# Projection of the attention heads in a decoder: bias added to the residual earlier, weights loaded in the stage before, four banks for sums, sums ahead of the norm

### What does this kernel compute?

```python
attn = jax.nn.softmax(attn, axis=-1)
out = jnp.einsum('bhqk,bhkd->bhqd', attn, v)
out = out.transpose(0, 2, 1, 3).reshape(Bx, Nx, C)
return out @ proj_w + proj_b
...
def _layernorm(x, axis=-1, eps=1e-05):
    m = jnp.mean(x, axis=axis, keepdims=True)
    v = jnp.var(x, axis=axis, keepdims=True)
    return (x - m) / jnp.sqrt(v + eps)
```

### Which lines change?

Weights, bias and the buffers of copied heads move into the space of V, of which the first half is no longer read once half of the pairs are through. The heads' stage loads the weights and the bias there, copies the first group's heads, and adds the bias to all of X on GpSimd. The projection writes to four banks, one for each tile of a group; VectorE adds X straight to a bank's sums, and takes a group's sums before the norm of the group before it. Residual sums and statistics have two buffers.

```diff
 # self_attention_heads, sync engine, behind the loop over pairs
+                sp.wait_ge(to_done, NPR // B)
+                sp.dma_start(glob["c_pw"], w["proj_w"].rearrange("(k p) n -> p k n", p=P))\
+                    .then_inc(glob["c_p_loaded"], 16)
+                sp.dma_start(glob["c_pb"][:, 0], w["proj_b"].to_broadcast([P, D])).then_inc(glob["c_p_loaded"], 16)
                 sp.wait_ge(o_done, STEPS)
...
+            @block.gpsimd
+            def _(pool):
+                pool.wait_ge(to_done, NPR // B)
+                stage_heads(pool, glob, 0)
+                pool.wait_ge(glob["c_p_loaded"], 32)
+                for g in range(G):
+                    part = glob["X"][:, g * GT:(g + 1) * GT]
+                    pool.tensor_tensor(part, part, glob["c_pb"].to_broadcast([P, GT, D]), ALU.add)
...
+def stage_heads(pool, glob, g):
+
+    for st in range(GT):
+        a = pool.tensor_copy(glob["c_xs"][g % 2][:, st].rearrange("p (h d) -> p h d", d=HD),
+                             glob["ATT"][:, g // 2 * NH:(g // 2 + 1) * NH, g % 2 * GT + st])
+    return a
 # attention_out
...
-        r = c.sb("c_r", [P, GT, D])
+        r = c.sb("c_r", [P, 2, GT, D])
...
-        acc = c.ps("c_acc", [P, 2, 512])
+        acc = c.ps("c_acc", [P, GT, 512])
...
-                sp.dma_start(pw[:], w["proj_w"].rearrange("(k p) n -> p k n", p=P)).then_inc(s["loaded"], 16)
-                sp.dma_start(pb[:], w["proj_b"].to_broadcast([P, D])).then_inc(s["loaded"], 16)
...
-                stage(0)
-                stage(1)
+                for g in range(1, G):
+                    stage(g)
                 for g in range(G):
-                    if g + 2 < G:
-                        stage(g + 2)
-                    rstd_group(pool, s, g + 1, mv, rstd, glob, GT)
+                    rstd_group(pool, s, g + 1, mv[:, g % 2], rstd[:, g % 2], glob, GT)
...
                     for st in range(GT):
                         n = GT * g + st
-                        if n >= 2:
-                            pe.wait_ge(s["acc_done"], n - 1)
+                        if n >= GT:
+                            pe.wait_ge(s["acc_done"], n - GT + 1)
...
                 def residual(g):
-                    dve.drain()
                     for st in range(GT):
                         dve.wait_ge(s["acc_ready"], GT * g + st + 1)
-                        dve.tensor_tensor(r[:, st], acc[:, st % 2, 0:D], pb[:], ALU.add).then_inc(s["acc_done"], 1)
-                    dve.drain()
-                    dve.tensor_tensor(r[:], r[:], X[:, g * GT:(g + 1) * GT], ALU.add)
-                    stats(dve, s, lambda i: r[:, i], st6, mv, GT)
+                        dve.tensor_tensor(r[:, g % 2, st], acc[:, st, 0:D], X[:, g * GT + st], ALU.add)\
+                           .then_inc(s["acc_done"], 1)
...
                 for g in range(G):
                     residual(g)
-                    norm(g)
+                    if g:
+                        norm(g - 1)
+                    stats(dve, s, lambda i: r[:, g % 2, i], st6[:, g % 2], mv[:, g % 2], GT)
+                norm(G - 1)
 # decoder
...
+            spent = glob["V"][:].rearrange("p h a d -> p (h a d)")
+            glob["c_pw"] = spent[:, 0:KD * D].rearrange("p (k n) -> p k n", k=KD)
+            glob["c_pb"] = spent[:, KD * D:KD * D + D].rearrange("p (a n) -> p a n", a=1)
+            glob["c_xs"] = [spent[:, at:at + GT * D].rearrange("p (t n) -> p t n", t=GT)
+                            for at in (KD * D + D, spent.shape[1] // 2)]
```

More of the change, by code:

```diff
@@ L748, in attention_out @@
         c = Ctx(nc, stack)
-        vals = glob["e_vals"]
-        xs = c.sb("c_xs", [P, 2, GT, D])
+        vals, xs, pw = glob["e_vals"], glob["c_xs"], glob["c_pw"]
         xT = c.sb("c_xT", [P, 2, KD, GW])
-        pw = c.sb("c_pw", [P, KD, D])
-        pb = c.sb("c_pb", [P, D])
-        r = c.sb("c_r", [P, GT, D])
-        st6 = c.sb("c_st6", [P, GT, 6])
-        mv = c.sb("c_mv", [P, GT, 2])
-        rstd = c.sb("c_rstd", [P, GT])
+        r = c.sb("c_r", [P, 2, GT, D])
+        st6 = c.sb("c_st6", [P, 2, GT, 6])
+        mv = c.sb("c_mv", [P, 2, GT, 2])
+        rstd = c.sb("c_rstd", [P, 2, GT])
         tb = c.ps("c_tb", [P, 2, KD, 512])
-        acc = c.ps("c_acc", [P, 2, 512])
-        names = ["loaded", "xs_ready", "tb_ready", "tb_done", "acc_ready", "acc_done", "mv_ready", "rstd_ready"]
+        acc = c.ps("c_acc", [P, GT, 512])
+        names = ["xs_ready", "tb_ready", "tb_done", "acc_ready", "acc_done", "mv_ready", "rstd_ready"]
         s = dict(zip(names, c.sems(*["c_" + n for n in names])))
@@ L780, in stage @@
                         pool.wait_ge(s["tb_ready"], KD * (g - 1))
[L781 to L784, removed]
-                stage(0)
-                stage(1)
+                    stage_heads(pool, glob, g).then_inc(s["xs_ready"], 1)
+                for g in range(1, G):
+                    stage(g)
                 for g in range(G):
-                    if g + 2 < G:
-                        stage(g + 2)
-                    rstd_group(pool, s, g + 1, mv, rstd, glob, GT)
+                    rstd_group(pool, s, g + 1, mv[:, g % 2], rstd[:, g % 2], glob, GT)
             @block.tensor
@@ L795, in turn @@
                 def turn(g):
-                    pe.wait_ge(s["xs_ready"], g + 1)
+                    if g:
+                        pe.wait_ge(s["xs_ready"], g)
                     for k in range(KD):
@@ L800, in turn @@
                         for st in range(GT):
-                            t = pe.transpose(tb[:, g % 2, k, st * P:st * P + P], xs[:, g % 2, st, k * P:k * P + P], ident[:])
+                            t = pe.transpose(tb[:, g % 2, k, st * P:st * P + P], xs[g % 2][:, st, k * P:k * P + P], ident[:])
                         t.then_inc(s["tb_ready"], 1)
                 def project(g):
-                    if g == 0:
-                        pe.wait_ge(s["loaded"], 32)
                     pe.wait_ge(s["tb_done"], KD * g + KD)
@@ L809, in project @@
                         n = GT * g + st
-                        if n >= 2:
-                            pe.wait_ge(s["acc_done"], n - 1)
+                        if n >= GT:
+                            pe.wait_ge(s["acc_done"], n - GT + 1)
                         for k in range(KD):
-                            mm = pe.matmul(acc[:, st % 2, 0:D], xT[:, g % 2, k, st * P:st * P + P], pw[:, k],
+                            mm = pe.matmul(acc[:, st, 0:D], xT[:, g % 2, k, st * P:st * P + P], pw[:, k],
                                            start=k == 0, stop=k == KD - 1)
@@ L817, in _ @@
                 turn(0)
+                pe.wait_ge(glob["c_p_loaded"], 32)
                 for g in range(G):
@@ L845, in norm @@
                     for st in range(GT):
-                        dve.tensor_scalar(X[:, g * GT + st], r[:, st], mv[:, st, 0:1], rstd[:, st:st + 1],
-                                          ALU.subtract, ALU.mult)
-                dve.wait_ge(s["loaded"], 32)
+                        dve.tensor_scalar(X[:, g * GT + st], r[:, g % 2, st], mv[:, g % 2, st, 0:1],
+                                          rstd[:, g % 2, st:st + 1], ALU.subtract, ALU.mult)
                 for g in range(G):
                     residual(g)
-                    norm(g)
+                    if g:
+                        norm(g - 1)
+                    stats(dve, s, lambda i: r[:, g % 2, i], st6[:, g % 2], mv[:, g % 2], GT)
+                norm(G - 1)
 def mlp_weights(tile):
@@ L2621, in decoder @@
             glob["e_vals_stored"], glob["e_vals_back"] = ca.pool_dma_sems("e_vals_stored", "e_vals_back")
+            spent = glob["V"][:].rearrange("p h a d -> p (h a d)")
[3 more added lines that the diff above has]
+                            for at in (KD * D + D, spent.shape[1] // 2)]
+            glob["c_p_loaded"], = ca.pool_dma_sems("c_p_loaded")
             self_attention_heads(nc, glob, a, scr)
```

### Where does the old version spend its time?

One profiled execution on the slowest core, in us unless ns is written; L12 is line 12 of the kernel. 1 busy time (PEld: TensorE's weight loads), 2 busy tenths in 40 slices (PEclk: granted clock), 3 DMA queues, 4 the chain that ended last, 5 costly groups with the idle time before them and its releaser, 6 DMA issues. The chain is left out here.

```text
span 2065.1 us, 24569 instructions
## 1 busy us (share of the span) xinstructions
PE 1860.3 (90%) x8828; PEld 1260.1 (61%) x8828; DVE 1260.9 (61%) x1897; ACT 766.4 (37%) x1371; POOL 292.2 (14%) x294
## 2 busy tenths in 40 slices
PE   7999999999999759997899994999977878999997
PEld 5888873333333536666777773455555656878886
DVE  6434458888886447885533357677675974355363
ACT  4543327777776302223111210554433332122121
POOL 4102000000000010003610035344440100000000
PEclk9999998999999979997999997999987998999999
DMA  6213211111111301224822213100001500000000
GB/s 206 93 41 112 57 42 32 32 32 32 32 43 59 106 28 57 70 70 134 284 78 62 62 57 108 26 1 0 1 0 41 184 1 3 1 10 0 10 11 11
DMA packets 77055, 115.04 MB, mean 56 GB/s; under 512 B 13269, under 2 KB 58773, under 8 KB 76949
## 3 DMA queue, kind: packets, MB, share of 16 engines
q1 hardware_dynamic: 58261, 77.52, 12.2%
q0 software_dynamic: 13072, 31.00, 4.8%
q10 hardware_dynamic: 5616, 5.11, 0.7%
HBM read 86.02 MB, written 27.43 MB: 55 GB/s over the span
## 5 line engine op out<-in xcount | busy, mean ns | idle before, releaser
L648 DVE TENSOR_REDUCE at_nm<-at_s 128x1 f32<-128x1024 f32 x240 | 285.1, 1221 | 58.7 <-PE at_s L513 58.4
L633 ACT ACTIVATE at_prob<-at_s 128x512 f32<-128x512 f32 x512 | 270.5, 603 | 118.8 <-PE at_s L532 116.7
L2440 PE MATMUL i_hb<-i_h,mlp_w 128*128 128x512 f32 x1280 | 302.1, 398 | 2.3 <-DVE i_h L2539 2.3
L2440 PEld LDWEIGHTS i_hb<-i_h,mlp_w 128*128 128x128 f32 x1280 | 240.1, 190 | 63.4 <-DVE i_full L2561 5.7
L532 PE MATMUL at_s<-odd 49*128 49x512 f32 x512 | 205.9, 480 | 4.1 <-DMA odd<-at_nmp 1.3
L2090 PE MATMUL g_ch<-g_ws,g_hT 128*128 128x512 f32 (+1 forms) x448 | 182.6, 548 | 4.4 <-DVE g_qk L2209 3.3
L513 PE MATMUL at_s<-odd 48*128 48x512 f32 x480 | 174.0, 465 | 10.6 <-DVE at_nm L648 9.7
L513 PEld LDWEIGHTS at_s<-odd 48*128 48x128 f32 x480 | 80.6, 199 | 144.9 <-DVE at_nm L648 78.9
L546 PE MATMUL at_pv<-at_prob,V 128*17 128x512 f32 x1024 | 141.8, 627 | 0.2
L2537 DVE CAST i_h<-i_full 128x512 fp32r<-128x512 f32 x96 | 43.6, 454 | 148.1 <-ACT i_full L2524 145.2
L307 DVE TENSOR_TENSOR qkv_hid<-X,qkv_hid 128x512 fp32r<-128x512 f32 x96 | 90.9, 953 | 63.3 <-ACT qkv_hid L288 63.2
(11 more groups left out here) (314 smaller groups left out, 3098.9 us busy)
## 6 DMA issues: line engine op xcount, KB each, us to landing
odd<-scr_qk SPq DMA_DIRECT2D x192, 64.0 KB, 2.3
e_share<-in_mlp_shares_dram SPq DMA_DIRECT2D x16, 704.0 KB, 4.1
f_egu<-in_w_gu_dram SPq DMA_DIRECT2D x8, 704.0 KB
X<-in_w_dram SPq DMA_DIRECT2D x5, 1024.0 KB, 6.4
scr_slots_x<-f_zeros SPq DMA_DIRECT2D x39, 128.0 KB, 1.9
f_xg<-scr_slots_x SPq DMA_DIRECT2D x39, 128.0 KB, 2.4
scr_slots_y<-f_yo ACTq DMA_DIRECT2D x39, 128.0 KB, 2.6
scr_qk<-qkv_parts SPq DMA_DIRECT2D x8, 512.0 KB, 2.7
```

The lines of the kernel that those rows point to most:

```text
L633: act.activation(prob[:, (NQ * i + kt) % PB, 2 * h + qh], s2[:, n % 3], ACT.Exp, scale=float(HD) ** -0.5).then_inc(p_ready, 1)
L648: dve.tensor_reduce(nm[:, a % 2, at:at + 1], s1[:, n % 2], AX.X, ALU.max, negate=True)\
L2440: mm = pe.matmul(out, read(lhsT(part)), read(rhs(part)), start=k == 0 and part == 0, stop=k == last and part == 1)
```

### How long did it take before?

| what | before |
|---|---|
| median of 3 runs | 2083.44 us (2078.59 to 2083.72) |
| the profiled execution, its own time | 2066.95 us |
| its span in the trace | 2065.1 us |
| TensorE matmul busy | 1860.3 us, 90% of the span |
| VectorE busy | 1260.9 us, 61% |
| ScalarE busy | 766.4 us, 37% |
| GpSimd busy | 292.2 us, 14% |
| granted TensorE clock, mean of the span | 0.943 |
| granted clock 680 to 700 us (end of the heads) | 1.00 |
| granted clock 705 to 715 us, 720 to 730 us (stage changed here) | 0.67, 0.66 |
| granted clock 762 to 770 us, 780 to 800 us (cross-attention) | 0.65, 1.00 |

### What did the forecast say?

It took the stage as a serial chain in which no engine is full: 8 us gained at the front and 12 to 17 in the loop, together 20 to 25, taken as 22, giving 2061 us, in 2048 to 2073.

### Faster or slower?

Faster: a run takes 1.4% less time than it did.

| what | before | after |
|---|---|---|
| median | 2081.02 us (4 runs; 2078.97 in 11 later ones) | 2049.09 us (4 runs, 2044.75 to 2053.74) |
| ratio to before (its 4 runs), 95% interval | | 0.9858 [0.9823, 0.9893] |
| span of the profiled execution | 2065.1 us | 2042.7 us |
| the stage: end of the heads' last normalisation to end of the last norm | 56.5 us (700.78 to 757.3) | 28.1 us (703.45 to 731.5) |
| first projection, behind the heads' last normalisation | 11.9 us | 3.6 us |

The kernel is 1.4% faster, about 30 us (22 to 37 us by the interval). The two profiled spans differ by 22.4 us only.

What follows compares the result with a forecast made beforehand.

Steps and rivals of the forecast that it cites:

- The front: Start of the stage behind the heads: first projection near 704.5 us instead of 712.65 us, 8 us gained.
- The loop: First projection to last norm: 28 to 33 us where it was 44.7, so 12 to 17 us gained.
- the start until the first sum: Start of the projection loop: the fill, added to the larger engine's work and the tail; no separate size given.
- VectorE's 23 us: Projection loop: four adds, statistics and norms a group, 5.7 us, 23 us in all on VectorE.
- TensorE's four groups: Projection loop: 5.5 or 3.8 us a group by matmul pace, with 1.8 us or less of transposes between groups.
- a tail of about 8 us: End of the projection loop: statistics, power and two norms, about 8 us added to the larger engine's work.
- 5.5 us a group: TensorE in the projection loop: its need a group where 16 matmuls took 5.53 us.
- the prediction's other value, 3.8 us: TensorE in the projection loop: its need a group where eight matmuls took 1.89 us.
- the prediction's 5.7 us: VectorE in the projection loop: four adds, statistics and norms take 5.7 us a group.
- The wide adds: Projection loop: VectorE's four wide adds are removed, 4.9 us.
- The feared cost: Heads' stage: GpSimd's adds hold VectorE's row maxima 13 us, TensorE slows, 16 us more: about 2090 us; slower 0.03.

### Why was the prediction right in direction and too small?

The cause of the gain, as the runs show it: the stage between the heads and the cross-attention fell from 56.5 to 28.1 us, because a chain of waits was taken apart and TensorE, no longer pausing in it, kept its faster pace. Putting the parts back one at a time cost the stage 9.5 us (weights and first copy loaded in the stage again), 10.1 us (two banks and the norm ahead of the next sums again) and 3.7 us (bias added in the loop again): 23.3 of the 28.4 us. The other 5.1 us were put back by no run. With the kernel before unchanged but unread matmuls in TensorE's pauses, the stage was 7.1 us shorter at the same order of work: that is what the pace alone gives, and it overlaps with the second part.

The prediction had 2061 us, in 2048 to 2073. The measured 2049.09 us lies 1 us above the low end, and two of its four executions (2044.75 and 2045.27) lie below it: the mechanism was right, the size only just inside.

- **The front: right.** The prediction had the first projection start 8 us sooner, with the weights, the bias and the first group's copy in place. It starts 3.6 us behind the heads' last normalisation instead of 11.9, and 11.8 with the weights loaded and the first group copied in the stage again.

- **The loop: right in kind, mis-sized.** The prediction had 28 to 33 us from the first projection to the last norm, added up from the start until the first sum, the larger of VectorE's 23 us and TensorE's four groups, and a tail of about 8 us; it took 24.5. VectorE's 23 us already held all four groups whole, and the tail counted the last group's statistics and the last two norms a second time: from VectorE's first sum (708.6 us) to the end of the last norm it was 23.0 us with its waits, and the 6.3 us from the end of the last sums (725.2) are part of them. The statistics and two norms so counted twice are 5.5 us by single instructions' durations, about what was lacking. On TensorE's side 5.5 us a group was too much: it came from the first group of the kernel before, where sixteen matmuls took 346 ns each, a pace that was itself a result of the pauses. After the change they took 4.09 us in the first group and 3.62 us in the second, near the prediction's other value, 3.8 us; all four groups took 16.3 us (707.05 to 723.3). Once running, VectorE set the pace: its groups of statistics start at 711.7, 717.3, 722.1 and 726.9 us, 4.8 us a group, where the prediction's 5.7 us added up single instructions' durations, which overlap by a little.

- **The wide adds: right, with less on the path.** They were 4.9 us of VectorE; putting them back cost 3.7 us, because VectorE then waits 1.1 us less for sums and for GpSimd's 1/sqrt(variance).

- **A term that was left out.** The stage behind starts on the same TensorE. Its first stretch, up to the first values matmul, fell from 23.2 to 20.5 us, at a granted clock of 0.74 instead of 0.63, a mixture of TensorE's two levels, 1.2 and 2.4 GHz. Before, TensorE had been busy for 27.5 of the 56.3 us ahead of it, after for 19.2 of 28.0. That it takes no new order, only TensorE without its pauses, shows in the kernel before with unread matmuls in those pauses: there, in one execution, the stretch took 20.4 us at a clock of 0.76. The Trainium skill, "TensorE: Matmul & The Clock Gate", Part 1, says that "the default state is throttled, and activity releases the throttle". The traces agree: with the unread matmuls the first sixteen projections took 3.72 us instead of 5.53.

- **The feared cost didn't come.** The prediction's way to a slower kernel was GpSimd's adds holding VectorE's row maxima in the heads' stage. The adds took 2.37 us each, not the estimated 3.2, and started at 666.3 us, when the last row maximum had begun at 658.1. From VectorE's last copy of maxima, just ahead of the adds, to its end the heads' stage took the same 42.5 us before the change, after it, and with the adds taken out again. The Trainium skill, "GPSIMD Engine Reference", section 3.1, has an add of two float32 tensors 1.96 times as long on GpSimd as on VectorE. Here the same shape took 2.37 us there and 1.23 us on VectorE, 1.93 times.

The sum of the whole: 8.3 us at the front, 20.2 in the loop and 2.7 behind it are 31 us in the two profiled executions; the medians differ by 32 us (four runs of the kernel before) or 30 us (eleven later ones). The prediction's 22 us lacked about 6 us of the loop and the 2.7 us behind it. How the loop's gain divides between the banks and the order isn't settled beyond 3 to 4 us each, since the two were put back singly in one execution each, on another chip of the machine than the other variants, and the clock at the start of the stage differed (1.00 there, 0.65 in the kernel after).

### What carries over to other kernels?

A short stage between two busy ones is often a chain in which no engine is full: look at what each first instruction waits for, load and copy ahead in the stage before, and give the producer as many banks as the consumer needs to go away for. Don't carry the duration of a matmul from a stage with pauses into one without them: take it at both levels that the trace shows, and ask which of them the new loop will have, in this stage and at the start of the next. When you add a tail to the work of the busiest engine, check that the engine's work doesn't hold it already. Undoing two edits together can cost more than the sum of each alone: 10 us against 3 to 4 each here, with projections busy for 18.3 us instead of 14.6 and 15.9.

### What did the runs show of the hardware?

- The same heads' code took 359.3 us in one execution and 374.0 us in another (first to last of its 16 reciprocals), and the granted clock differs with it: 0.93 and 0.86 between 400 and 500 us. That spread is larger than most single parts of this change, so the parts are read from the stage and not from the whole.

```profile
400.00:500.00 100.00, 95.44 (x562) 33.92 (x560) 82.36 (x80) 72.00 (x140) 0.00 (x0) 0.93 0.14 38
```

```profile
400.00:500.00 100.00, 95.65 (x532) 33.96 (x528) 78.03 (x76) 68.43 (x132) 0.00 (x0) 0.86 0.12 33
```

The first line is the kernel before, the second the same kernel with unread matmuls in the pauses of the later stage, an edit that lies behind this stretch; TensorE is busy for the same 95.5 us in both and gets 562 and 532 matmuls done.

- After the same short pause at the end of the heads, the stage began, over its first 3.5 us, at a granted clock of 0.65 to 0.67 in three of the five profiled kernels whose first group and weights were ready early (the kernel after, that with two banks and the old order, that with the bias in the loop), and at 1.00 in the other two (the old order alone, two banks alone); TensorE's code ahead of it was the same. The record has those two on another chip than the other variants, so whether the chip or the execution makes the difference stays open.

- The loads of the weights and the bias landed 8.8 and 7.1 us after their issue in the kernel before, where they were issued 3.7 and 8.0 us behind a store of 2464 KB on the same queue, and 2.6 and 3.2 us after it in the kernel after, where they were issued 37 us ahead of that store. That it is the store that holds them is the nearest reading; no run moves the store itself.
